# Shift copies moved into the convolution stage, and the first layer norm and input bias folded into neighbouring steps

### What does this kernel compute?

```python
def _layernorm(x, axis=-1, eps=1e-05):
    m = jnp.mean(x, axis=axis, keepdims=True)
    v = jnp.var(x, axis=axis, keepdims=True)
    return (x - m) / jnp.sqrt(v + eps)

# first layer: v is _layernorm(x); w_in 512 x 256, w_a and w_b 256 x 1 x 64 taps
z = jnp.einsum('bth,eh->bet', v, w_in) + b_in[None, :, None]
za, zb = (z[:, :h, :], z[:, h:, :])
ca = _causal_dw_conv(za, w_a, b_a)     # padded with 63 zeros ahead of each sequence
cb = _causal_dw_conv(zb, w_b, b_b)
gated_a = ca * jax.nn.sigmoid(cb)
gated_b = cb * jax.nn.sigmoid(ca)
cat = jnp.concatenate([gated_a, gated_b], axis=1)
y = jnp.einsum('bet,he->bth', cat, w_out) + b_out[None, None, :]
x = x + _layernorm(y)
x = x + _layernorm(experts(_layernorm(x)))   # top-64 tokens of each batch for each of 16 experts
```

### What was edited?

The mean of x is taken out by centring each row of `w_in` once, ahead of its transposes, so TensorE turns the raw x, held in a ring of 4 tiles; the factor 1/sqrt(var + eps) is applied as a row scale where z leaves PSUM, tiles 0 and 2 on VectorE and tiles 1 and 3 on ScalarE. The bias is not added to z: the padding is written as minus the bias, and the bias times the sum of the taps joins the bias of the convolution. The shift copies go by chunk: VectorE writes the upper half of the windows, ScalarE the lower half, two chunks ahead of TensorE, between the copies of results. The projection loops are unrolled.

```diff
+    def early_windows(q, lo, hi, first):
+
+        return zw_t[lo:hi, :].rearrange("p (a c w) -> p a (c w)", a=2, w=W)[:, :, q * PAIRS * W + first:(q + 1) * PAIRS * W:2]
+
+    def later_windows(q, lo, hi, first):
+
+        part = zw_t[lo:hi, :].rearrange("p (a n w) -> p a n w", a=2, w=NB)[:, :, q * PAIRS * B:(q + 1) * PAIRS * B, :]
+        return part[:, :, :, first:first + NB - 3:2]
...
+        def load_x(b):
+            sp.wait_ge(xT_ready, b - XRING + 1)
+            sp.wait_ge(x_bn, b - XRING + 1)
+            sp.dma_start(x_in[b % XRING], x_v[b]).then_inc(x_loaded[b % XRING], 16)
+        for b in range(XRING, B):
+            load_x(b)
...
-        def norm_x(b, s):
+        def rstd_x(b, s):
+            if later(b, 2):
+                _hold(pool, z_out_v, 2 * b - 2, pool_passed)
+                _hold(pool, z_out_a, 2 * b - 2, pool_passed)
             scalars(0, s, NT, b, x_stats, x_rstd)
-            if later(b, 2):
-                _hold(pool, xT_ready, b - 1, pool_passed)
-            for i in range(NT):
-                op = pool.tensor_scalar(xn[s][:, i, :], x_in[s][:, i, :], negm[0][s][:, i:i + 1],
-                                        rstd[0][s][:, i:i + 1], ALU.add, ALU.mult)
-            op.then_inc(xn_ready, 1)
+
+        def pad_before(b):
+            pool.tensor_scalar(zw[0:BLK, :, b * NB:b * NB + 1].rearrange("p c o -> p (c o)"), bin_sb[0:BLK, :], -1.0, 1.0,
+                               ALU.mult, ALU.mult).then_inc(pad_ready, 1)
         pool.wait_ge(mhalf_ready, 1)
-        norm_x(0, 0)
-        norm_x(1, 1)
-        _pairs(pool, 2, B, norm_x)
-
-        pool.wait_ge(z_biased, 1)
-        pool.memset(zw[0:BLK, :, 0:W:NB], 0.0).then_inc(pad_zeroed, 1)
+        rstd_x(0, 0)
+        rstd_x(1, 1)
+        pool.wait_ge(z_out_v, 1)
+        pool.wait_ge(bin_in, 16)
+        for b in range(2, B):
+            rstd_x(b, b % 2)
+            pad_before(b - 2)
+        pad_before(B - 2)
+        pad_before(B - 1)
...
+        def turn_x(b, s):
+            pe.wait_ge(x_loaded[b % XRING], _landed(b, b % XRING, 1, XRING))
+            if later(b, 2):
+                pe.wait_ge(xlo_ready, b - 1)
+            for k in range(DB):
+                for i in range(NT):
+                    op = pe.transpose(ps[:, 2 * s + k, i * P:(i + 1) * P], x_in[b % XRING][:, i, k * P:(k + 1) * P], ident[:, :])
+            op.then_inc(xT_ready, 1)
...
+        pe.wait_ge(win_centred, CB)
...
-            project(b, s, range(NT // 2))
+            project(b, s, range(1))
             if first:
                 pe.wait_ge(taps_out, 1)
+            turn_x(b + 1, 1 - s)
+            if first:
                 pe.wait_ge(wout_out, 1)
-            turn_x(b + 1, 1 - s)
-            project(b, s, range(NT // 2, NT))
-        projection(0, 0, first=True)
-        _pairs(pe, 1, B - 1, projection)
+            project(b, s, range(1, NT))
+        for b in range(B - 1):
+            projection(b, b % 2, first=b == 0)
         project(B - 1, 1)
-
-        pe.wait_ge(z_biased, NT * B)
-        pe.wait_ge(z_shifted, B)
-        pe.wait_ge(pad_zeroed, 1)
-
         def convolve(q, s):
+            pe.wait_ge(shifted_v, q + 1)
+            pe.wait_ge(shifted_a, q + 1)
             pe.wait_ge(hankel_loaded[s], _landed(q, s, len(HANKEL_PARTS), HRING))
             for g in range(2):
                 if q in (0, HRING // 2) and g == 0:
                     pe.wait_ge(corner_zeroed[2 * q // HRING], 16 * HRING // 2 * len(HANKEL_ZEROS))
                 if q >= HRING:
                     pe.wait_ge(conv_out_v if g == 0 else conv_out_a, q - HRING + 1)
+                if q == 0 and g == 0:
+                    pe.wait_ge(pad_ready, B)
...
-        def shift_windows(b, s):
-
-            for i in range(NT):
-                act.wait_ge(z_biased, NT * b + i + 1)
-                tile = b * NB + 2 * i + 1
-                op = act.activation(zw[BLK:P, :, bass.ds(b * NB + 2 * i, 1)], zw[0:BLK, :, bass.ds(tile, 1)], ACT.Copy)
-                if i < NT - 1:
-                    op = act.activation(zw[0:BLK, :, bass.ds(b * NB + 2 * i + 2, 1)], zw[BLK:P, :, bass.ds(tile, 1)], ACT.Copy)
-            op.then_inc(z_shifted, 1)
+        def out_z(b, s, i):
+            act.wait_ge(z_ready, NT * b + i + 1)
+            act.wait_ge(x_rstd, b + 1)
+            act.activation(zw[:, :, b * NB + 2 * i + 1:b * NB + 2 * i + 2].rearrange("p c o -> p (c o)"), ps[:, 4 + i, :],
+                           ACT.Copy, scale=rstd[0][s][:, i:i + 1]).then_inc(z_out_a, 1)
+
+        def shift_down(q):
+            act.activation(later_windows(q, 0, BLK, 2), later_windows(q, BLK, P, 1), ACT.Copy).then_inc(shifted_a, 1)
...
+        act.wait_ge(win_mean, 2)
+        for c in range(CB // 2, CB):
+            act.activation(raw_win[:, c, :], raw_win[:, c, :], ACT.Identity, bias=win_sum[:, c:c + 1]).then_inc(win_centred, 1)
...
         def projection(b, s):
             round_x(b + 1, 1 - s)
-            shift_windows(b, s)
-        projection(0, 0)
-        _pairs(act, 1, B - 1, projection)
-        shift_windows(B - 1, 1)
+            if b == 0:
+                act.wait_ge(hankel_written, 48)
+                act.wait_ge(tapsum_ready, 1)
+            out_z(b, s, 1)
+            out_z(b, s, 3)
+        for b in range(B - 1):
+            projection(b, b % 2)
+        out_z(B - 1, 1, 1)
+        out_z(B - 1, 1, 3)
...
-        _rounds(act, 0, NCH, HRING, conv_out)
+        act.wait_ge(z_out_v, 2 * B)
+        act.wait_ge(z_out_a, 2 * B)
+        for q in range(SHIFT_AHEAD):
+            shift_down(q)
+        for q in range(NCH):
+            conv_out(q, q % HRING)
+            if q + SHIFT_AHEAD < NCH:
+                shift_down(q + SHIFT_AHEAD)
...
-        def bias_z(b, tiles=range(NT)):
-            for i in tiles:
-                dve.wait_ge(z_ready, NT * b + i + 1)
-                dve.tensor_tensor(zw[:, :, bass.ds(b * NB + 2 * i + 1, 1)].rearrange("p c o -> p (c o)"), ps[:, 4 + i, :],
-                                  bin_sb[:, :], ALU.add).then_inc(z_biased, 1)
-
-        stats_x(0, 0)
-        stats_x(1, 1)
-        dve.wait_ge(win_hi_ready, 1)
-        dve.tensor_tensor(win_lo[:, :, :], ps[:, 4:6, :], win_hi[:, :, :].bitcast(F32), ALU.subtract).then_inc(win_lo_ready, 1)
+        def out_z(b, s, i):
+            dve.wait_ge(z_ready, NT * b + i + 1)
+            dve.wait_ge(x_rstd, b + 1)
+            dve.tensor_scalar(zw[:, :, b * NB + 2 * i + 1:b * NB + 2 * i + 2].rearrange("p c o -> p (c o)"), ps[:, 4 + i, :],
+                              rstd[0][s][:, i:i + 1], None, ALU.mult).then_inc(z_out_v, 1)
+
+        def shift_up(q):
+            dve.tensor_copy(early_windows(q, BLK, P, 0), early_windows(q, 0, BLK, 1)).then_inc(shifted_v, 1)
+
+        dve.wait_ge(win_in, 16)
+        dve.tensor_reduce(win_sum[:, :], raw_win[:, :, :], AXIS.X, ALU.add).then_inc(win_mean, 0 + 1)
+        dve.wait_ge(win_mean, 1)
+        dve.tensor_scalar(win_sum[:, :], win_sum[:, :], -1.0 / D, None, ALU.mult).then_inc(win_mean, 1)
+        dve.wait_ge(win_mean, 2)
+        for c in range(CB // 2):
+            dve.tensor_scalar(raw_win[:, c, :], raw_win[:, c, :], win_sum[:, c:c + 1], None, ALU.add).then_inc(win_centred, 1)
         for k in range(DB):
             dve.wait_ge(first_x_hi if k == 0 else xhi_ready, 1)
             op = dve.tensor_tensor(xT_lo[0][:, k, :], ps[:, k, :], xT_hi[0][:, k, :].bitcast(F32), ALU.subtract)
         op.then_inc(xlo_ready, 1)
+        dve.wait_ge(win_hi_ready, 1)
+        dve.tensor_tensor(win_lo[:, :, :], ps[:, 4:6, :], win_hi[:, :, :].bitcast(F32), ALU.subtract).then_inc(win_lo_ready, 1)
+        stats_x(0, 0)
         dve.wait_ge(taps_T, 1)
         for a in range(2):
             op = dve.tensor_copy(tapsT[:, :, a, :], ps[0:TAPS, 3, a * D:(a + 1) * D].rearrange("p (q c) -> p q c", c=PAIRS))
         op.then_inc(taps_out, 1)
-
-        def projection(b, s, first=False, more=True):
-            if more:
-                stats_x(b + 2, s)
-            if first:
-                dve.wait_ge(bin_in, 16)
+        dve.tensor_reduce(tapsum[:, :], raw_wab, AXIS.X, ALU.add).then_inc(tapsum_ready, 1)
+
+        def projection(b, s):
+            if b == 0:
+                dve.wait_ge(tapsum_ready, 1)
                 dve.wait_ge(hankel_written, 48)
                 dve.wait_ge(wout_out, 1)
-            bias_z(b, range(NT // 2))
-            split_x(b + 1, 1 - s)
-            bias_z(b, range(NT // 2, NT))
-        projection(0, 0, first=True)
-        projection(1, 1)
-        _pairs(dve, 2, B - 2, projection)
-        projection(B - 2, 0, more=False)
-        bias_z(B - 1)
+            out_z(b, s, 0)
+            if b < B - 1:
+                split_x(b + 1, 1 - s)
+            out_z(b, s, 2)
+            if b == 0:
+                stats_x(1, 1)
+            if b + 2 < B:
+                stats_x(b + 2, s)
...
+        dve.wait_ge(small_in, 16 * 6)
+        dve.tensor_tensor(tapsum[:, :], tapsum[:, :], bin_c[:, :], ALU.mult).then_inc(tapsum_ready, 1)
```

(110 more changed lines are left out.)

### What did one profiled run look like?

How to read it: one execution, slowest core, us unless ns; L and a number is a source line. 1 busy time by engine, 2 the same in 40 slices (tenths; PEclk the granted TensorE clock), 3 DMA queues, 4 the chain that set the end, 5 groups by cost and what they waited for, 6 DMA issues and landing times.

```text
span 620.1 us, 11145 instructions
## 1 busy us (share of the span) xinstructions
PE 510.6 (82%) x3550; PEld 448.0 (72%) x3550; DVE 365.4 (59%) x788; ACT 336.1 (54%) x542; POOL 308.7 (50%) x310
## 2 busy tenths in 40 slices
PE   3978749998898999722999999999999999999300
PEld 3766639997787888520788898888888888889300
DVE  4787632125998888575475555556665555554284
ACT  2799991113475667541365555555655565554164
POOL 5423700000466655453507666666676666634577
PEclk9988978998999999965799999999999999999755
DMA  7325225762043334721536555566766556623686
GB/s 223 83 68 169 70 65 184 228 205 69 19 152 103 101 121 133 247 76 36 166 137 161 130 117 136 154 161 161 169 165 148 124 114 151 160 25 36 139 260 203
DMA packets 64109, 83.24 MB, mean 134 GB/s; under 512 B 9296, under 2 KB 51152, under 8 KB 63056
## 3 DMA queue, kind: packets, MB, share of 16 engines
q1 hardware_dynamic: 51120, 65.30, 33.5%
q0 software_dynamic: 12288, 16.79, 15.5%
q10 hardware_dynamic: 672, 0.79, 0.5%
HBM read 60.43 MB, written 21.36 MB: 132 GB/s over the span
## 4 chain that ended last, share of the span: by engine, by line
PE 62%; DVE 15%; issue 7%; ACT 6%; POOL 5%; DMA 2%; ACTq 1%; DVEq 1%; POOLq 0%
PE ps L549 46%; PE ps L613 9%; PE ps L715 2%; PE ps L641 2%; ACT zw L835 2%; DVE bn L993 2%; DVE zw L1076 1%; DVE zw L1083 1%; POOL nmr L413 1%; ACT zw L797 1%; POOL rstd L410 1%; DVE zw L1028 1%; ACT zw L795 1%; DMA ffn_sum<-yrow,rowT 1%; DVE fin_bn L1260 1%
## 5 line engine op out<-in xcount | busy, mean ns | idle before, releaser
L1224 DVE TENSOR_TENSOR hid<-ps,silu 128x512 f32<-128x512 f32 x64 | 44.3, 691 | 115.4 <-PE ps L549 102.6
L410 POOL TENSOR_TENSOR rstd<-vare,mhalf 128x2 f32<-128x2 f32 (+1 forms) x40 | 30.5, 763 | 156.9 <-DVE vare L1007 156.9
L549 PE MATMUL ps<-rT_hi,w_hi 128*128 128x512 f32 x256 | 101.1, 395 | 1.4 <-DVE rT_lo L1214 1.4
L488 POOL DMA_INDIRECT ffn_sum<-yrow,sidx x48 | 77.6, 1617 | 47.2 <-ACT yrow L937 39.9
L549 PE MATMUL ps<-rT_lo,w_hi 128*128 128x512 f32 x256 | 100.7, 393 | 0.0
L549 PE MATMUL ps<-rT_hi,w_lo 128*128 128x512 f32 x256 | 100.5, 392 | 0.0
L549 PE MATMUL ps<-w_hi,hid_hi 128*128 128x256 f32 x256 | 73.6, 288 | 0.0
L549 PE MATMUL ps<-w_lo,hid_hi 128*128 128x256 f32 x256 | 72.5, 283 | 0.0
L549 PE MATMUL ps<-w_hi,hid_lo 128*128 128x256 f32 x256 | 72.5, 283 | 0.0
L923 ACT ACTIVATE silu<-ps 128x512 f32<-128x512 f32 x64 | 38.3, 598 | 55.2 <-PE ps L549 55.2
L480 POOL DMA_INDIRECT stage<-ffn_tokens,gidx x48 | 53.2, 1108 | 21.7 <-issue 11.0
(11 more groups left out here) (128 smaller groups left out, 1070.8 us busy)
## 6 DMA issues: line engine op xcount, KB each, us to landing
stage<-in_L_ffn_w SPq DMA_DIRECT2D x48, 512.0 KB, 5.0
x_region<-hankel_rows SPq DMA_DIRECT2D x16, 512.0 KB, 4.2
x_region<-in_L_attn_x SPq DMA_DIRECT2D x8, 512.0 KB, 3.8
x_region<-hankel_rows SPq DMA_DIRECT2D x32, 128.0 KB, 4.2
zw<-in_L_attn_x SPq DMA_DIRECT2D x16, 256.0 KB, 2.9
ffn_sum<-zeros SPq DMA_DIRECT2D x16, 256.0 KB, 2.6
ffn_tokens<-zw SPq DMA_DIRECT2D x16, 256.0 KB, 2.2
stage<-ffn_sum SPq DMA_DIRECT2D x8, 512.0 KB, 5.2
```

What stands on the lines that cost most here:

```text
L410: pool.tensor_tensor(rstd[k][s][:, 0:n], vare[k][s][:, 0:n], mhalf[:, 0:n], ALU.pow).then_inc(rstd_done, 1)
L488: pool.indirect_dma_start(out=acc_dram, out_offset=bass.IndirectOffsetOnAxis(ap=numbers[:, k:k + 1], axis=0), in_=yrow[s][:, k, :], in_off ...
L549: op = pe.matmul(o, a, m, start=n == 0, stop=n == len(todo) - 1)
L1224: dve.tensor_tensor(hid[f % 2][:, :], ps[:, 3 + 2 * (f % 2), :], silu[f % 2][:, :], ALU.mult).then_inc(hid_ready, 1)
```

### What were the times without the change?

| | |
|---|---|
| times of three executions | 623.89, 624.36, 622.71 us |
| span of the profiled execution, and its granted TensorE clock | 620.1 us, 0.924 of full speed |
| busy over the span | PE 510.6, DVE 365.4, ACT 336.1, POOL 308.7 us |
| 39 to 85 us (projection): busy | PE 35.34, DVE 33.45, ACT 45.41, POOL 18.11 of 46.00 us; clock 0.93 |
| 85 to 91 us (between the stages): busy | PE 0.11, DVE 0.00, ACT 5.92 of 6.00 us; clock 0.59 |
| 91 to 148 us (convolution): busy | PE 56.54, DVE 11.06, ACT 10.58, POOL 0.00 of 57.00 us; DMA share 0.54 |
| VectorE in the projection, mean of one | z tile 1.08 us, split of x 1.23 us, four bn_stats together 1.4 us |
| ScalarE in the projection, mean of one | rounding of x 1.02 us, shift copy 1.12 us |

### Faster or slower?

Faster: a run takes 3.3% less time than it did.

The changed kernel takes 602.44 us (median of 4 runs, 602.16 to 604.68) against 623.30 us for the kernel before, timed beside it: a ratio of 0.9674, with a 95% interval of 0.9652 to 0.9696, or 20.9 us less by the medians.

A forecast was written before the change was run, and what follows sets the result against it. ScalarE bounds the projection, TensorE the convolution; TensorE then binds the projection too. Gains of 17.4 us over seven batches and 4.1 behind the last tile, less 2 of backlog, make about 19.5: 623.9 - 19.5 = 604.4, predicted 604 us, range 598 to 611.

The forecast's parts named there:

- ScalarE set the projection's pace: Projection: ScalarE rounds one batch of x and makes 7 shift copies of 1.12 us, roundings 8.98 us apart.
- TensorE sets it afterwards: Projection after the change: TensorE binds at 6.5 us a batch; seven batches at 2.48 us give 17.4 us gain.
- the sum's other two terms: Ahead of the convolution: 4.1 us more gain behind the last tile of z, less 2 us for VectorE's backlog.
- The head is even, two batches lag: Start of the projection: head taken as even; first two batches given 2 us more for VectorE's backlog.
- the gain of a seventh batch: Projection: the sum counted seven batches, each gaining 8.98 - 6.5 = 2.48 us, together 17.4 us.
- The end of the projection: Behind the last tile of z: 7.13 us of copies become two chunks' shifts, some 3 us with waits; 4.1 gained.
- The convolution keeps its length: Convolution: result copy of 0.69 us plus shift of about 1.34 stays below TensorE's 3.54 a chunk; length stays 56.66.
- The side on which the prediction could have failed: Convolution: strided shifts of 2.9 us or more a chunk bind; at 5 us, 35 added, 639 us; slower: 0.02.

### Why was the prediction right?

It forecast 604 us, in a range of 598 to 611, and 602.44 was measured.

**ScalarE set the projection's pace.** Shown. The prediction read this from ScalarE's seven shift copies of 1.12 us a batch and its roundings of x, 8.98 us apart. With the shift copies alone moved into the convolution, where VectorE makes half of them, and with the norm, the bias and the projection's loops of before, the kernel took 605.33 against 623.07 us: 17.7 us, most of the gain. This is the main cause of the measured outcome. With the norm and bias folded and the loops unrolled, but the copies left in the projection and all of z on VectorE, the kernel took 624.88 us, no faster than before; with its loops unrolled and nothing else, the kernel before took 622.41 us, no clear difference. Nor is TensorE's clock the cause. From 40 to 60 us it rose from 0.88 to 1.00 with the change, but in the kernel with the fold and the copies in the projection it was 0.98 there, and a batch still took 9.4 us.

**TensorE sets it afterwards.** Shown in the trace, where 24 matmuls and 8 transposes follow each other with no gap. The term was slightly mis-sized: the prediction took 5.46 + 1.04 = 6.5 us a batch, and 5.46 + 0.87 = 6.33 was measured, since the transposes overlap the matmuls next to them. Over seven batches that is 1.2 us more gain. The forecast was 19.5 us ahead of the convolution and 20.64 came; the sum's other two terms were off by 0.3 us each, and these cancel.

**What the folded norm and bias are for.** The prediction gave two tiles of z a batch to ScalarE without pricing the other way. The runs do: with the copies moved and all four tiles on VectorE, a batch takes 6.95 to 7.0 us on VectorE and the kernel 605.3 to 605.4 us, with the old norm or the folded one alike; with the tiles split it takes 6.33 us and the kernel 602.44 us. The ratios to the kernel before, 0.9724 (to 0.9697) and 0.9674 (to 0.9696), stand just apart. The traces agree: the convolution starts at 70.25 us with the tiles split, and at 72.17 (old norm) and 73.06 us (fold) without. Against the latter, seven batches give 7 x (6.95 - 6.33) = 4.3 us, of which the way from the last tile to the first matmul takes 1.4 back. So the fold brings nothing by itself, and with the split that it goes with 2 to 3 us: it makes z's last step a row scale, which ScalarE applies as it copies. Before, the bias ran along the row, a sum of two tensors that VectorE did. That the split needs the fold is argued and not shown: no kernel with the bias taken out of z and the norm left on GpSimd, or with the old bias and z on two engines, was tried.

**The head is even, two batches lag.** The sum came out and its parts did not. The prediction took the start up to the projection as even and took off 2 us for VectorE, which has the moments of the first batches to make up. By the difference, 7 x (8.98 - 6.33) + (7.13 - 2.72) - 20.64, the loss was 2.3 us. But the head was not even: the first rounding in the loop comes 3.22 us earlier (17.46 against 20.68 us), though the first tile of z still waits for the store of the taps, at 19.0 us. The lag is there and smaller: roundings come at 24.18 and 31.55 us, 6.72 and 7.37 us after the one before, 1.4 us in all over twice the pace of 6.33. The larger loss lies at the other end. From the last rounding to the end of the last tile of z the kernel before took 9.13 us (74.63 to 83.76) and the kernel after 10.65 (56.88 to 67.53). It turns the next batch of x behind the first tile's matmuls, where it was the second's, so behind the last rounding TensorE still has 42 matmuls, 9.55 us, where it had 24, 5.75 us. There the sum counted the gain of a seventh batch. First rounding 3.22, six batches (74.63 - 20.68) - (56.88 - 17.46) = 14.53, last batch -1.52, behind the last tile 4.41: together 20.64 us. That 2 us fit was partly luck, as a gain and a loss that the prediction did not have nearly cancelled.

**The end of the projection.** Here too the total was near and its parts were not. The prediction allowed 3 us from the last tile of z to the first matmul, for two shifts of 1.34 us and waits; 70.25 - 67.53 = 2.72 us was measured. But VectorE's shift took 0.69 us, half of the row of a slab copy that it was priced from, and ScalarE spent 1.28 us on loading the table of the sigmoid. ScalarE's timeline of the kernel after:

```profile
66.41 1.11 ACT L814 ACTIVATE zw<-ps,rstd 128x512 f32<-128x512 f32 x1 [1.53 <-PE ps L567]
67.55 1.28 ACT L845 ACT_TABLE_LOAD   x1
68.84 0.20 ACT L845 ACTIVATE warm<-zeros 128x1 f32<-128x1 f32 x1
69.06 2.14 ACT L818 ACTIVATE zw<-zw 64x768 f32<-64x768 f32 x2
```

The load stands where it stood in the program, but before it came after the last shift copy, at 90.81 us, hidden under the convolution; now the first shift waits for it. In the two kernels with the copies moved and all of z on VectorE, ScalarE loads the table while it idles (at 62.52 us with the old norm), and the convolution starts 1.5 us (old norm) and 1.3 us (fold) after the last tile of z. By these, the load's place costs the kernel after some 1.2 to 1.4 us, which is an estimate: a kernel after with the load moved behind the first shifts was not tried. The Trainium skill, in ScalarE: Activation LUTs, section What ACT_TABLE_LOAD costs, gives about 1283 ns for the load and about 1380 ns more for a drain; the trace agrees with the first, and shows no room for the second, as the next instruction starts at 68.84 us.

**The convolution keeps its length.** Shown: 56.66 before, 56.61 after, and 56.65 us with every moved copy made twice. The side on which the prediction could have failed, shifts that outlast TensorE's chunk of 3.54 us, is real but further off than one more copy: with ScalarE's made three times a chunk took 3.99 us and the kernel 612.80 us.

### What carries over to other kernels?

Find the engine that is busy all the time in the stage at hand (19.74 of 20 us here), and look for a later stage where that engine idles and a different one sets the pace; copies moved there cost nothing here while an engine's work for a chunk, even with its copy made twice, stayed below TensorE's 3.54 us. Then only what must be done ahead of the first chunk is left to pay. Price the next limit too: once the copies were gone, VectorE bound at 7.0 us and only splitting its writes reached TensorE's 6.33. When work is reordered around a table load, see what the load now stands in front of. And check a sum by its terms and not only by its total: a pace times a number of batches says nothing of how the first and the last batch lie.

### What did the runs show of the hardware?

Durations of back to back VectorE instructions that don't need each other's results can't be added up. In the kernel before with only the copies moved, two tiles of z from 40.20 us take 2.03 us and the split behind them starts at 42.07, 0.16 us before they end; the next tiles start 0.09 us before the split ends. The moments, where most steps read the one before, showed no such gain (2.18 us from the first to the next tile, where their durations add up to 2.08). This made two expectations too high by 0.6 to 0.8 us a batch.

Engines that wrote strided columns of one SBUF tensor, `zw`, at once were often slower. In the kernel after, the tile of z that ScalarE wrote alone took 1.11 us (at 66.41 us). Two written at once, and one written while GpSimd wrote padding into `zw` (from 57.65 to 60.96 us), took

```profile
19.00 1.49 ACT L814 ACTIVATE zw<-ps,rstd 128x512 f32<-128x512 f32 x1 [0.52 <-DMA hankel_rows<-zw]
19.06 1.45 DVE L1066 TENSOR_SCALAR zw<-ps,rstd 128x512 f32<-128x512 f32 x1 [2.46 <-DMA hankel_rows<-zw]
58.26 1.39 ACT L814 ACTIVATE zw<-ps,rstd 128x512 f32<-128x512 f32 x1 [0.35 <-PE ps L567]
```

With the copies in the projection and the fold, ScalarE's copies from the upper to the lower partitions took 1.31 and 1.40 us beside three of VectorE's tiles in a row, and VectorE's three took 3.41 us where they took 2.99 without such copies. But it is no rule: the copy of that kind at 55.42 us took 1.12 us beside one tile of VectorE, and before the change the same copies took 1.12 beside VectorE's tile with the bias added. The Trainium skill, in SBUF — State Buffer, section SBUF: two separate sides, says that on the engines' side only the port pair shared by VectorE and GpSimd causes contention, and that ScalarE never waits. The two long copies read and write SBUF alone while GpSimd was idle, so their durations do not agree with it if SBUF is where the engines meet. What it is was not found out.

VectorE's shift of 64 x 1024 elements, each second one of a row, took 0.69 us, and the slab copy of 128 x 1024 elements which lie 64 apart 1.34 us. The Trainium skill, in VectorE: DVE Perf Modes, section Mode 2×_2P, says that a copy with one source and both ends in SBUF yields two elements a cycle, in float32 too. The shift, which took half the time of the slab copy for as many elements a partition, fits that; the slab copy doesn't, and no run here shows why.
